# Where the scalar engine copies a finished head's output in a fused attention and expert kernel

### What does this kernel compute?

```python
x = x + 0.5 * ffn(layernorm(x), Wr, W1, W2)         # 8 experts, top 2, gated
x = x + attn(layernorm(x), qkv_w, qkv_b, out_w, out_b)
x = x + 0.5 * ffn(layernorm(x), Wr, W1, W2)

# attn, with B = 4, T = 1024, D = 128, 16 heads of 8
q, k = apply_rotary(q), apply_rotary(k)
scores = einsum('bhqd,bhkd->bhqk', q, k) * SCALE
weights = softmax(scores, axis=-1)
attn = einsum('bhqk,bhkd->bhqd', weights, v)
return attn.transpose(0, 2, 1, 3).reshape(B, T, D) @ out_w + out_b
```

### What does the change do?

The copy of the finished head's output is issued by ACT behind exponential 3 of the next head, where it was issued behind exponential 4. Its waits are the same.

```diff
@@ -660,7 +660,7 @@
                         at_least(sc, probs_used, KB * (n - 1) + kb + 1)
                     nc.scalar.activation(probs[:, kb % PSLOTS, j * CH:(j + 1) * CH], score[i],
                                          ACT.Exp, scale=SCALE).then_inc(probs_ready, 1)
-                    if i == 4 and not first:
+                    if i == 3 and not first:
                         o_copy(r + (u - 1) // QSLOTS, (u - 1) % QSLOTS)
                     if i == 5 and not more:
                         xT_copy(NCH, 0, early_t)
```

### What did one profiled run look like?

How to read it: one execution, slowest core, us unless ns; L and a number is a source line. 1 busy time by engine, 2 the same in 40 slices (tenths; PEclk the granted TensorE clock), 3 DMA queues, 4 the chain that set the end, 5 groups by cost and what they waited for, 6 DMA issues and landing times.

```text
span 1360.2 us, 32042 instructions
## 1 busy us (share of the span) xinstructions
PE 1269.9 (93%) x10240; PEld 615.2 (45%) x10240; DVE 1112.3 (82%) x2306; ACT 816.2 (60%) x1540; POOL 142.5 (10%) x450
## 2 busy tenths in 40 slices
PE   5999999999899989999998999899989999999998
PEld 3766666666422222222222222222222677767776
DVE  7887877787779888888888888888886677777775
ACT  4433333333158888888888888888888423323332
POOL 1021112210211111111111111111110000000000
PEclk9999999999759999999999999999999999999999
DMA  6010111101221110101001100110011100000000
GB/s 201 1 47 14 36 47 47 47 21 28 67 60 31 31 39 30 29 29 39 30 29 33 36 30 29 37 32 29 29 41 31 40 26 26 26 22 13 24 3 15
DMA packets 52265, 48.49 MB, mean 36 GB/s; under 512 B 10080, under 2 KB 44768, under 8 KB 52192
## 3 DMA queue, kind: packets, MB, share of 16 engines
q1 hardware_dynamic: 52192, 47.61, 12.0%
HBM read 23.86 MB, written 23.33 MB: 35 GB/s over the span
## 4 chain that ended last, share of the span: by engine, by line
PE 82%; ACT 6%; issue 6%; DVE 4%; SPq 1%; ACTq 0%; DMA 0%; DVEq 0%
PE ps L765 22%; PE ps L906 19%; PE ps L893 18%; PE ps L752 15%; ACT probs L661 5%; PE ps L722 2%; PE ps L864 1%; DVE X L1092 1%; PE ps L742 1%; PE ps L686 1%; PE ps L883 1%; PE ps L729 1%; DVE act L1080 1%; PE ps L759 1%; SPq L320 0%
## 5 line engine op out<-in xcount | busy, mean ns | idle before, releaser
L1235 DVE TENSOR_REDUCE mx<-ps 128x1 f32<-128x1024 f32 x512 | 591.9, 1217 | 75.1 <-PE ps L864 69.4
L661 ACT ACTIVATE probs<-ps 128x512 f32<-128x512 f32 x1024 | 568.5, 594 | 93.0 <-PE ps L893 74.0
L906 PE MATMUL ps<-probs,vh 128*32 128x256 f32 x4096 | 329.6, 393 | 56.0 <-ACT probs L661 42.0
L590 ACT ACTIVATE sg<-ps,unscale 128x512 f32<-128x512 f32 x256 | 173.7, 687 | 307.0 <-PE ps L765 285.3
L893 PE MATMUL ps<-Q,K 51*128 51x512 bf16 x1024 | 333.2, 386 | 0.5 <-ACT probs L661 0.2
L864 PE MATMUL ps<-K,Q 48*128 48x512 bf16 x1008 | 328.1, 390 | 2.5 <-DVE mx L1235 2.0
L752 PEld LDWEIGHTS ps<-w,act 128*128 128x128 f32 x2048 | 247.9, 192 | 17.1
L752 PE MATMUL ps<-w,act 128*128 128x128 f32 x2048 | 249.0, 275 | 0.0
L1080 DVE SCALAR_TENSOR_TENSOR act<-ps,unscale,sg 128x512 f32<-128x512 f32 x256 | 183.5, 745 | 58.2 <-PE ps L765 19.8
L765 PE MATMUL ps<-x_hi,w_hi 128*128 128x512 f16 x512 | 194.6, 380 | 10.9 <-DVE act L1080 6.3
L1092 DVE SCALAR_TENSOR_TENSOR X<-ps,rw,X 128x128 f32<-128x128 f32 (+1 forms) x512 | 144.0, 344 | 61.9 <-PE ps L752 61.4
(11 more groups left out here) (84 smaller groups left out, 611.5 us busy)
## 6 DMA issues: line engine op xcount, KB each, us to landing
o_parts<-ot SPq DMA_DIRECT2D x64, 128.0 KB, 1.8
q_stack<-parts SPq DMA_DIRECT2D x48, 128.0 KB, 2.3
k_stack<-parts SPq DMA_DIRECT2D x48, 128.0 KB, 2.3
Q<-q_stack SPq DMA_DIRECT2D x64, 96.0 KB, 2.3
K<-k_stack SPq DMA_DIRECT2D x64, 96.0 KB, 2.3
probs<-w_in SPq DMA_DIRECT2D x8, 256.0 KB, 3.9
att<-o_parts SPq DMA_DIRECT2D x16, 128.0 KB, 2.6
rden<-rdens SPq DMA_DIRECT2D x16, 128.0 KB, 2.5
```

The costliest lines, as they stand in the source:

```text
L590: nc.scalar.activation(sg[:, j, :], hid[2 * j], ACT.Silu, scale=unscale[:, e, 2 + j:3 + j]).then_inc(silu_done, 1)
L661: nc.scalar.activation(probs[:, kb % PSLOTS, j * CH:(j + 1) * CH], score[i], ACT.Exp, scale=SCALE).then_inc(probs_ready, 1)
L906: last = nc.tensor.matmul(opsum[VW * c:VW * (c + 1), :], vh[:, u % 2, kb, :], probs[:, kb % PSLOTS, c * QW:(c + 1) * QW], start=(kb == 0), ...
L1235: nc.vector.tensor_reduce(mx[:, u % 2, t:t + 1], pair.rearrange("p a b -> p (a b)"), AX_X, ALU.max).then_inc(max_read, 1)
```

### How long did it take before?

| what | before |
|---|---|
| time, median of 3 runs (lowest to highest) | 1358.84 us (1358.19 to 1359.8) |
| the profiled execution, its time / its span | 1362.02 us / 1360.2 us |
| PE busy, share of the span | 1269.9 us, 93% |
| DVE busy | 1112.3 us, 82% |
| ACT busy | 816.2 us, 60% |
| exponentials (ACT, line 661): busy, mean | 568.5 us, 594 ns, 1024 of them |
| products with the values (PE, line 906): idle of PE just before them | 56.0 us, 42.0 of it put down to line 661 |
| output copies (ACT, line 649) | 64, 378 ns each, first at 404.2 us, last at 1059.0 us |

### What was predicted before the run?

No engine was taken to bound the whole head; TensorE bounds its first third, stalled by the output copy. 0.57 us times some 62 heads gave 35 us, so 1324, stated as 1325 us with some wait returning, range 1320 to 1336.

### What happened to the run time?

Faster: a run takes 2.5% less time than it did.

| | before | after |
|---|---|---|
| time, median of 4 runs (lowest to highest) | 1358.56 us (1358.19 to 1359.8) | 1324.26 us (1323.61 to 1325.49) |
| the profiled execution, its time / its span | 1362.02 / 1360.2 us | 1324.05 / 1322.1 us |
| ratio of the times, 95% interval | | 0.9747 (0.973 to 0.9764) |
| output copies, first and last start | 404.2 and 1059.0 us | 401.1 and 1020.8 us |

A forecast was written before the change was run, and what follows sets the result against it.

The forecast's parts named there:

- The cause: TensorE's block 0 product, in each head's first third, waits 0.87 us for the old head's output copy, whose bank it overwrites.
- The releaser in the profile: At the block 0 product, the row names an exponential, but the wait that ends last is for the copied output.
- The size per head: On the scalar engine, the copy moves ahead of exponential 4 by one pitch of the burst, 1.70 / 3 = 0.57 us.
- The other wait of the copy: The old head's last product is done at 704.72, before the copy's new start near 705.08.
- Room behind the product: Exponential 4 starts 0.26 us later, 5 ends unchanged, 6 begins just behind it; the vector engine keeps 0.46 us idle.
- The delayed exponential 4: Adverse case in every head: it holds up a score bank, putting 0.26 us on the chain, 16 us, so 1375 us.
- wait for exponential 5: Before exponential 6, a few tenths of a wait may come back, so 1325 us was said in place of 1324.
- The sum: Over the attention stage, 0.57 us times the 62 or so steady heads is 35 us, so 1324, stated as 1325 us.

### Why was the prediction right, and where its terms were off?

**The cause.** TensorE's first product of a head overwrites the bank that the scalar engine still has to copy, and all of TensorE's later work stands behind this product. It was said that the copy releases it, and that the standstill ahead of it, 0.87 us a head, is on the path. That is shown, and the earlier release is the main cause of the gain: with the copy moved up, the product came 0.62 us sooner behind exponential 2 (the third of the head's 16 exponentials) and the head was 0.61 us shorter (10.37 to 9.76 us). With the copy moved up but the product held for exponential 4, the kernel took 1348.85 us, not 1324.26. With the copy left alone and score 6 (the piece of scores that TensorE makes right behind the product) put ahead of it, it took 1332.03 us, from 1358.5.

**The releaser in the profile.** It was said that the exponential which the profile's row for the product names is not what the product waits for. The traces agree. In one head of four of before the same wait, 1.00 us, is put down to the copy (line 649), and in the others, 0.87 us, to an exponential. The profile of before has, for the copied output:

```profile
who waited for it (us, times):
  PE ps L906: 14.0, 14
```

An instruction that has several waits is given to one releaser only, so what it overwrites had to be read from the program.

**The size per head.** It was put at one pitch of the exponentials, 1.70 / 3 = 0.57 us; it measured 0.62. The copy behind exponential 4 also waited until score 4 was there. The profile's row of three exponentials in one burst hid this, since a small gap inside a burst isn't shown: exponential 4 started at 705.15, 1.10 us behind exponential 2, and the copy 1.60 us behind it, against 0.97 us after the change.

**The other wait of the copy.** It was said that the last product of the old head, whose result is copied, is done by the time the copy moves to. It was: that product ended at 694.02 and the copy began at 694.31, with no idle time of the scalar engine before it.

**Room behind the product.** It was said that exponential 4 would start 0.26 us later, that exponential 5 would end where it did and leave almost no gap before exponential 6, and that the vector engine would keep 0.46 us of idle. Two of these terms were off by the same short wait for score 4, which now passes behind the copy: exponential 4 started only 0.14 us later (1.24 us behind exponential 2, not 1.10), and exponential 5 ended 0.13 us sooner (2.34 us behind it, not 2.47). Measured besides: 0.19 us before exponential 6 in three heads of four and 0.33 in the fourth, where 0.68 was; the vector engine kept 0.42 or 0.55. The delayed exponential 4 held up no score bank either: it ended at 695.20, and the transposition of the maxima, the first to need its bank, began at 695.69, right behind the matmuls ahead of it. Nothing else became the limit, so no wait for exponential 5 came back, for which 1 us in all had been set aside.

**The sum.** 62 heads at 0.57 us gave 35 us and 1324, and 1325 was forecast; 1324.26 was measured. That it fits this well is in part luck, since two misses cancel. The 61 intervals between copies with the usual pattern became 633.94 - 596.28 = 37.7 us shorter, 2.4 more than the 35.3 us of 62 x 0.57 us. The last two intervals became 2.6 us longer (20.83 to 23.43 us), as the granted clock fell in the last head; in the kernel that holds the product for exponential 4, where it did not fall, they took 21.21 us. This is the window table of the kernel after (busy us of TensorE, its weight loads, the vector engine, the scalar engine and GpSimd, and then the granted clock):

```profile
1004.00:1014.00 10.00, 9.39 (x83) 3.30 (x81) 2.76 (x11) 8.37 (x18) 0.00 (x0) 1.00 0.04 15
1014.00:1021.00 7.00, 6.69 (x45) 1.60 (x44) 2.07 (x19) 3.44 (x8) 0.00 (x0) 0.52 0.00 0
1021.00:1030.00 9.00, 8.80 (x49) 5.11 (x50) 4.63 (x9) 4.86 (x7) 0.00 (x0) 1.00 0.27 82
```

For 7 us TensorE ran at about 1.2 GHz, just ahead of the last copy at 1020.76. The profile of before has no such stretch in this stage. Within the stage, 37.7 - 2.6 = 35.1 us were gained, which is 654.8 - 619.7. The two spans differ by 38.1 us, since the stage also began 3.2 us sooner: ahead of it, TensorE was at 1.2 GHz from 357 to 401 us in the trace of before, and in that of after from 358 to 365 and from 372 to 396 us (granted clock 0.50, against 0.54 and 0.51). The change doesn't touch that part, and the profiled execution of before, 1362.02 us, stands 3.5 us above its median, so these 3 us are not counted as gain. The mean granted clock of whole executions fits this: the profiled one of before had 0.984, and seven later ones had 0.985 to 0.989, those at 0.989 taking 1358.03 to 1358.54 us. All four of after had 0.984 or 0.985. Where in the kernel the clock was low in executions without a profile is not shown.

### What carries over to other kernels?

When one engine drains a PSUM bank that TensorE writes again, look in TensorE's order for the first instruction that overwrites the bank: what stands behind it is late by as much as the drain. Put the drain in its engine's queue right where its data are ready, ahead of work that nobody waits for yet; or, where that can't be done, put work of TensorE that doesn't need the bank ahead of the overwrite, which here gave 26.5 us, where moving the copy gave 34.3. Measure the offset from one fixed event to the release, and the period. If their difference stays the same over several variants (8.29 to 8.30 us over four here), the path runs through that release.

### What did the runs show of the hardware?

A standstill of TensorE that was only half a microsecond longer came with a cost beyond its own length. With the copy behind exponential 5, TensorE stood still for 1.36 us (1.49 in one head of four) in each 10.86 us, and the granted clock fell from 2.4 to 1.2 GHz in ten heads of this stage, with some 18 of the 48.5 us lost. With 0.87 us (1.00 in one of four) in each 10.37 us, as before the change, it did not fall once in the stage. The executions without a profile point the same way: the mean granted clock of the whole kernel was 0.973 to 0.976 in all four with the copy behind exponential 5, and 0.985 to 0.989 in seven of before. The Trainium skill, in "TensorE: Matmul & The Clock Gate", section "A second HAM failure mode: psum-queue depth-cycling", tells of a kernel whose clock goes up and down though the engine pauses only briefly between groups of matmuls; the trace with the copy behind exponential 5 agrees, at pauses of 1.36 to 1.49 us. What tells the ten heads from the others, which have the same pauses, stays open. The length of a standstill does not decide alone: the clock also fell for 7 us in the last head of the changed kernel, where the longest standstill before the fall was 0.51 us, and not in the last head of before, where it was 0.79 us.
